# A two-layer decoder on one core: order of ScalarE's copies and exponentials, row groups for two small matmuls, and a four-way rotary exchange

## The diff under test

ScalarE copies both transposed halves of a unit's probabilities ahead of both exponentials of the next unit (before, one exponential stood ahead of the first copy and one between the two). Scores of a unit are four products of 64 rows and 256 columns: a row half of Q and K holds four key heads with both rotary halves, and the two row halves write different banks. Kbd is half as wide. The rotary halves lie 32 partitions apart, so that the exchange is four copies of 32 partitions where it was two of 64. In step F1 the second rank-16 operand stands also in rows 32 to 47, and the products of the two banks alternate between the two row groups; step Z copies z twice. The weights, the own-head mask and the sign are laid out to match.

```diff
-                pool.tensor_tensor(Kbd[:, r % 2, :].rearrange("p (g k) -> p g k", g=8),
-                                   KT[:, b * SEQ:(b + 1) * SEQ].unsqueeze(1).to_broadcast([P, 8, SEQ]),
-                                   own_head.unsqueeze(2).to_broadcast([P, 8, SEQ]),
+                pool.tensor_tensor(Kbd[:, r % 2, 0:256].rearrange("p (g k) -> p g k", g=4),
+                                   KT[:, b * SEQ:(b + 1) * SEQ].unsqueeze(1).to_broadcast([P, 4, SEQ]),
+                                   own_head.unsqueeze(2).to_broadcast([P, 4, SEQ]),
                                    ALU.mult).then_inc(s_kbd, 1)
...
+            def swap_quarters(r, u, n):
+                if r >= 2:
+                    act.wait_ge(s_rope, r - 1)
+                for at, of in ((0, 32), (32, 0), (64, 96), (96, 64)):
+                    ins = act.activation(SW[at:at + 32, r % 2, 0:n], bank("pp", u)[of:of + 32, 0:n], ACT.Copy)
+                return ins
...
-                    act.activation(zT[:, st.group * GT:(st.group + 1) * GT], bank("pp", u)[0:RANK, :],
-                                   ACT.Copy).then_inc(by_act["pp"], 1)
+                    cols = slice(st.group * GT, (st.group + 1) * GT)
+                    act.activation(zT[0][:, cols], bank("pp", u)[0:RANK, :], ACT.Copy)
+                    act.activation(zT[1][:, cols], bank("pp", u)[0:RANK, :], ACT.Copy).then_inc(by_act["pp"], 1)
...
-                    swap_halves(st.rope, st.q, 512).then_inc(by_act["pp"], 1)
+                    swap_quarters(st.rope, st.q, 512).then_inc(by_act["pp"], 1)
                     act.wait_ge(full["pp"], st.kv.n + 1)
-                    swap_halves(st.rope + 1, st.kv, P)
+                    swap_quarters(st.rope + 1, st.kv, P)
...
-                    exponential(unit, 0)
                     if unit.exp_late:
                         late = unit
                     else:
+                        exponential(unit, 0)
                         exponential(unit, 1)
                 if st.kind == "T":
...
                         act.activation(dst, src, ACT.Copy).then_inc(by_act["tr"], 1)
-                        if late:
-                            exponential(late, 1)
-                            late = None
+                    if late:
+                        exponential(late, 0)
+                        exponential(late, 1)
+                        late = None
...
+                    if task.kind == HD16:
+                        pe.wait_ge(s_kbd, unit.kbd + 1)
+                        ps = [take("sc", u) for u in st.sc]
+                        for i in range(2):
+                            for t in range(2):
+                                rows = slice(64 * t, 64 * t + 64)
+                                ins = pe.matmul(ps[t][:, 256 * i:256 * i + 256], QT[rows, unit.i, 2 * i:2 * i + 2, :],
+                                                Kbd[rows, unit.kbd % 2, 0:256], start=True, stop=True)
+                                if i:
+                                    ins.then_inc(full["sc"], 1)
+                        continue
...
-                    for i2, u in enumerate(st.sc):
-                        ps = take("sc", u)
-                        for e in range(2):
-                            at = task.group * GT + (2 * i2 + e) * P
-                            ins = pe.matmul(ps[:, e * ROW:(e + 1) * ROW], zT[:, at:at + P],
-                                            c2_sb[:, sub * ROW:(sub + 1) * ROW], start=True, stop=True)
-                        ins.then_inc(full["sc"], 1)
+                    ps = [take("sc", u) for u in st.sc]
+                    for e in range(2):
+                        for r in range(2):
+                            at = task.group * GT + (2 * r + e) * P
+                            ins = pe.matmul(ps[r][:, e * ROW:(e + 1) * ROW], zT[r][:, at:at + P],
+                                            c2_sb[r][:, sub * ROW:(sub + 1) * ROW], start=True, stop=True)
+                            if e:
+                                ins.then_inc(full["sc"], 1)
```

More of the change, by code:

```diff
@@ L509, in part @@
             return ap.rearrange("p (a b) -> p a b", a=shape[0]) if len(shape) == 2 else ap
-        own_head = part(8)
+        own_head = part(4)
         masked = part(1)
@@ L535, in decoder_kernel @@
         VBf = VB[:, :, :].rearrange("p a n -> p (a n)")
-        zT = AUX[0:RANK, 0:TOK]
+        zT = [AUX[32 * r:32 * r + RANK, 0:TOK] for r in range(2)]
         chosen = QTf[:, 0:1024].bitcast(BF16).rearrange("p (r i n) -> p r i n", r=2, i=TILES)
@@ L545, in decoder_kernel @@
         c1_sb = Ef[:, 128:192].rearrange("p (c n) -> p c n", c=KC)
-        c2_sb = Ef[0:RANK, 192:192 + INTER]
+        c2_sb = [Ef[32 * r:32 * r + RANK, 192:192 + INTER] for r in range(2)]
         silu = PTf.rearrange("p (r c n) -> p r c n", r=2, c=2)
@@ L807, in _ @@
                     sp.dma_start(c1_sb, c1T.rearrange("(c p) n -> p c n", p=P)).then_inc(s_fc, 16)
-                    sp.dma_start(c2_sb, c2T).then_inc(s_fc, 16)
+                    for r in range(2):
+                        sp.dma_start(c2_sb[r], c2T).then_inc(s_fc, 16)
                 done = None
@@ L1013, in _ @@
                             src = bank("tr", u)[:, :]
+                        elif unit.task.kind == HD16:
+                            dst = PT[:, unit.n % 2, i * 512:(i + 1) * 512].rearrange("p (b h q) -> p h b q", b=2, h=2)
+                            src = bank("tr", u)[:, :].rearrange("p (h b q) -> p h b q", h=2, b=2)
                         else:
@@ L1166, in _ @@
                     dve.tensor_copy(ident_b, ident[:, :]).then_inc(s_fcb, 1)
-                    dve.wait_ge(s_fc, 48)
+                    dve.wait_ge(s_fc, 64)
                     dve.tensor_copy(ties, ties_f).then_inc(s_fcb, 1)
@@ L1422, in _ @@
                         pe.wait_ge(s_rope, unit.rope_done)
+                    if task.kind == HD16:
[9 more added lines that the diff above has]
+                        continue
                     for i, u in enumerate(st.sc):
                         ps = take("sc", u)
[L1425 to L1430, removed]
+                        if task.kind == CROSS0:
                             for b in range(GB):
@@ L1506, in _ @@
                 if st.kind == "Z":
-                    pe.wait_ge(s_fc, 48)
+                    pe.wait_ge(s_fc, 64)
                     pe.wait_ge(s_fcb, 2)
@@ L1586, in constants @@
     c["causal"] = np.where(np.arange(SEQ)[None, :] > (p % SEQ)[:, None], np.float32(FUTURE), np.float32(0))
-    c["own_head"] = (((p % 64) // 8)[:, None] == np.arange(8)[None, :]).astype(np.float32)
+    c["own_head"] = (((p % 32) // 8)[:, None] == np.arange(4)[None, :]).astype(np.float32)
     c["iota"] = (p[:, None] + P * np.arange(4)[None, :]).astype(np.float32)
@@ L1595, in constants @@
     cos, sin = tables(SEQ, 16)
-    sign = np.where(p < 64, -1, 1).astype(np.float32)
+    sign = np.where(p % 64 < 32, -1, 1).astype(np.float32)
     c["rope16"] = np.stack([cos.T[p % 8], sin.T[p % 8] * sign[:, None]], 1).astype(np.float32)
@@ L1622, in by_half @@
     def by_half(w, heads):
-        w = w.reshape(DIM, 8, heads // 8, 2, 8)
-        return w.transpose(0, 2, 3, 1, 4).reshape(DIM, heads * 16)
+        w = w.reshape(DIM, 2, 4, heads // 8, 2, 8)
+        return w.transpose(0, 3, 1, 4, 2, 5).reshape(DIM, heads * 16)
     def out_rows(w):
```

## The computation

```python
# self-attention, both layers (H = 32, Hkv = 8, dh = 16)
q = rope((x @ Wq).heads(32)); k = rope((x @ Wk).heads(8)); v = (x @ Wv).heads(8)
attn = softmax(where(causal, q @ k.T / sqrt(16), -inf))
x = layernorm(x + (attn @ v) @ Wo)
# feed-forward of layer 0 (RANK = 16, 56 blocks of 32)
inter = xf @ c1_w.T @ c2_w.T
idx = argmax(inter.reshape(B * T, 56, 32), axis=-1) + arange(0, 1792, 32)
h = relu(einsum('bkm,bm->bk', w1[idx], xf))
x = layernorm(x + einsum('bk,bkm->bm', h, w2t[idx]))
```

## The kernel as it stood

| what | value |
|---|---|
| median of 3 runs (lowest to highest) | 3858.37 us (3856.16 to 3859.7) |
| the profiled execution, time | 3857.21 us |
| its span in the trace | 3855.4 us |
| TensorE matmuls, busy | 3691.8 us (96%) |
| VectorE busy | 2028.7 us (53%) |
| ScalarE busy | 951.4 us (25%) |
| GpSimd busy | 942.0 us (24%) |
| mean granted TensorE clock | 0.987 of full speed |
| 2300 to 2400 us (stage 3): TensorE, VectorE, ScalarE busy | 90.46, 85.07, 48.79 us |
| 1000 to 1500 us (stage 1): TensorE, VectorE, ScalarE busy | 500.00, 140.77, 132.47 us |

### Its profile

The page is one execution under the profiler, slowest core; times in us unless marked ns, Lnnn a source line. Parts: engine busy times, 40 slices in busy tenths (PEclk is TensorE's granted clock), DMA queues, the critical chain, the costliest instruction groups (busy, mean ns, idle before and its releaser), DMA issues. The chain is left out here.

```text
span 3855.4 us, 38601 instructions
## 1 busy us (share of the span) xinstructions
PE 3691.8 (96%) x14365; PEld 2028.6 (53%) x14392; DVE 2028.7 (53%) x3331; ACT 951.4 (25%) x1946; POOL 942.0 (24%) x844
## 2 busy tenths in 40 slices
PE   7898999999999999999999988899999999999998
PEld 5554555555555555544444555556665655444443
DVE  6885322322322322333444578845554356999995
ACT  3443322222222222211000144422222322000000
POOL 4454433333333333300000145401011010000000
PEclk9999999999999999999999999999999999999999
DMA  4000000000000000100000100010000000111111
GB/s 174 28 1 21 18 23 6 28 1 28 1 28 28 1 28 1 28 19 11 12 22 11 48 1 12 1 48 12 21 12 27 6 6 17 31 35 33 33 27 44
DMA packets 83542, 89.63 MB, mean 23 GB/s; under 512 B 28304, under 2 KB 59408, under 8 KB 82720
## 3 DMA queue, kind: packets, MB, share of 16 engines
q1 hardware_dynamic: 83360, 87.16, 7.4%
HBM read 82.96 MB, written 4.19 MB: 23 GB/s over the span
## 5 line engine op out<-in xcount | busy, mean ns | idle before, releaser
L1364 PE MATMUL pp<-HT,W 128*128 128x512 f32 (+2 forms) x3904 | 1330.1, 493 | 29.4 <-DMA HT<-x_T 13.9
L1364 PEld LDWEIGHTS pp<-HT,W 128*128 128x128 f32 (+1 forms) x3904 | 632.4, 191 | 626.4 <-issue 609.0
L1364 PE MATMUL ou<-W,OT 128*128 128x512 f32 x1920 | 852.2, 595 | 10.4 <-DVE X L1279 9.6
L1364 PEld LDWEIGHTS ou<-W,OT 128*128 128x128 f32 x1920 | 355.0, 190 | 436.8 <-issue 399.8
L902 POOL TENSOR_TENSOR E<-E,small 128x512 f32<-128x512 f32 x256 | 264.4, 1054 | 1104.6 <-DVE small L1262 1104.6
L1279 DVE TENSOR_TENSOR X<-X,ou 128x512 f32<-128x512 f32 x448 | 303.3, 680 | 433.7 <-PE ou L1364 433.1
L874 POOL TENSOR_TENSOR SW<-SW,AUX 128x512 f32<-128x512 f32 x160 | 203.4, 1271 | 553.3 <-ACT SW L933 553.2
L1190 DVE TENSOR_TENSOR QT<-pp,AUX 128x512 f32<-128x512 f32 x128 | 88.5, 691 | 427.1 <-ACT SW L933 427.1
L941 ACT ACTIVATE E<-E 128x512 f32<-128x512 f32 x256 | 161.2, 630 | 613.9 <-DVE E L1252 352.0
L932 ACT ACTIVATE SW<-pp 64x512 f32<-64x512 f32 x224 | 122.6, 547 | 731.3 <-PE pp L1364 730.3
L1364 PEld LDWEIGHTS pp<-W,HT 128*128 128x128 f32 x2304 | 267.4, 192 | 17.0 <-issue 15.8
(11 more groups left out here) (103 smaller groups left out, 3711.0 us busy)
## 6 DMA issues: line engine op xcount, KB each, us to landing
W<-cross_q SPq DMA_DIRECT2D x8, 1024.0 KB, 5.5
W<-cross_o SPq DMA_DIRECT2D x8, 1024.0 KB, 8.5
HT<-x_T SPq DMA_DIRECT2D x4, 1024.0 KB, 11.8
X<-x_tok SPq DMA_DIRECT2D x4, 1024.0 KB, 15.0
HT<-ctx_T SPq DMA_DIRECT2D x4, 1024.0 KB, 15.8
HT<-ctx_T SPq DMA_DIRECT2D x16, 256.0 KB, 4.6
out<-X SPq DMA_DIRECT2D x4, 1024.0 KB, 4.3
W<-w1T SPq DMA_DIRECT2D x7, 512.0 KB, 4.1
```

The source lines that it names most:

```text
L1364: ins = pe.matmul(ps, lhsT, rhs, start=i == 0, stop=i == len(pairs) - 1)
```

## Timing with the edit

Run time stayed within half a per cent, down by 0.19%.

The changed kernel takes 3852.51 us (median of 11 runs, 3848.21 to 3853.03), the kernel before 3858.37 us beside it; the ratio is 0.9981, 95% interval 0.9972 to 0.9990. The forecast was 3804 us, between 3775 and 3833. The span of the profiled execution goes from 3855.4 to 3846.6 us (the changed kernel's profiled execution, at 3848.41 us, was among its shorter ones).

What follows compares the result with a forecast made beforehand. TensorE was taken to bound stage 2 and, with VectorE close behind, the two self-attention stages. Stage 2's 24 us plus a net 30 us in both self-attention stages made 54 us, giving 3804 us, range 3775 to 3833.

Steps and rivals of the forecast that it cites:

- the price of the exchange: Self-attention stages: extra copies about 1.7 us a quarter, some 0.6 us hidden; VectorE's wait grows about 0.7 us a quarter.
- ScalarE would reach the exchange earlier: Self-attention stages: ScalarE comes to the exchange's copies earlier, which hides some 0.6 us of about 1.7 us a quarter.
- The shorter scores: Self-attention stages: score products of the 64 units fall from 142.8 us to 73 us on TensorE.
- VectorE would not follow all of it: Self-attention stages: some 130 us of TensorE is freed, but VectorE gains less, net 15 us a stage.
- VectorE's whole wait for scores: Stage 3: VectorE's 24.1 us of waiting for scores in 290 us should go; the same taken for both self-attention stages.
- The rank-16 products by row groups: Stage 2: 224 products fall from 55.7 us to 32 us on TensorE, 24 us won whole.
- The values' wait for the probabilities' copies: Self-attention stages: TensorE's 60.8 us wait mostly goes, since both copies no longer stand behind an exponential.

## Review

### Why the prediction was wrong

**The main cause.** The kernel became only 6 us faster because the four-way rotary exchange cost 46 us, and the shorter score products for which it was made brought nothing. With the exchange put back to two copies alone the kernel took 3806.5 us where the changed one takes 3852.5 us. (That kernel leaves out part of the computation, since it exchanges other halves than the rotary embedding needs; the work of its engines is otherwise the same.) With the old scores and the old exchange together, and nothing left out, it took 3802.5 us.

**The failed step: the price of the exchange.** The prediction took about 1.7 us of extra copies a quarter (two of 0.59 us, two shorter) and let 0.7 us of them reach VectorE, 18 to 20 us in both stages. Its own working gives more: it called 0.6 us of the 1.7 us hidden, which leaves 1.1 us a quarter, or 35 us over 32 quarters, and it has no reason for the other 0.4 us. Measured are 46 us, 1.4 us a quarter. VectorE's two waits behind the exchange show it too: over the whole span they came to 67.0 us before, 113.8 us in the changed kernel and 70.7 us with the exchange put back to two copies. The copies' own lengths were right (2 x 589 + 2 x 269 ns = 1.7 us); what failed was the step that hid most of them. It supposed that ScalarE would reach the exchange earlier. But in most quarters ScalarE does not set that start: in the order of time it stands idle for 1.7 us until TensorE's projection is done, then copies for 3.5 us while VectorE waits 3.3 us, and from 2190 to 2490 us it waited for the projection ahead of 10 of 14 exchanges. The projection stands behind the transposes, and these behind GpSimd's division, which waits for VectorE's own sums.

**The narrow copies too.** With the queries' wide exchange alone back to two copies the kernel took 3820.3 us: the wide copies account for 32 us, the keys' narrow ones for 14 us. Each is most of its copies' own time over 32 quarters (2 x 589 ns x 32 = 38 us; 2 x 269 ns x 32 = 17 us).

**What the prediction left out: the clock.** TensorE's granted clock, a mix of its levels 1.2 and 2.4 GHz, fell from 0.91 and 0.98 of full speed to 0.86 and 0.91 in two stretches of stage 3, and the projection's products took 175.4 us instead of 152.7 us. With needless products ahead of TensorE's waits for the division, and all the copies kept, the clock came to 0.93 and 1.00 and the kernel took 3836.9 us, 16 us less. Some of the loss is thus paid through the clock; that this 16 us and the copies' direct cost add up to the 46 us was not shown.

**The shorter scores.** They took 65 us off the score products (142.8 to 77.9 us busy) where 70 us was forecast, and the prediction also said that VectorE would not follow all of it. It followed none: with two-copy exchange, scores by row halves took 3806.5 us and scores by whole rows 3802.5 us. TensorE's saved time became waits, for GpSimd's division above all (49.7 us in the changed kernel, 3.6 us before; with two-copy exchange 36.7 us by row halves and 20.1 us by whole rows).

**The gain in the self-attention stages.** The prediction let VectorE's whole wait for scores go, 24 us a stage or 48 us. The trace of before has 43.9 us of it in both stages together, and 17.6 us stayed in the changed kernel, so that 26 us went. The times agree: with the exchange by two copies the kernel was 51.5 us under before, of which stage 2 gave 22.8 us, so about 29 us was there to be had, not 48. It comes from the order of copies and exponentials and not from shorter scores: with the new order and the old scores and exchange the wait for scores was also 17.6 us and the gain 33 us, reckoned in the same way, and with the old order alone put back the wait was 53.0 us and the changed kernel became 24 us slower.

**What was right.** The rank-16 products by row groups: 24 us forecast, 22.9 us measured between the first and the last of them, in a stage where TensorE is busy 95 to 100% of the time. The values' wait for the probabilities' copies went as forecast, from 60.8 to 7.7 us.

So the sum was not 24 + 48 - 18 = 54 us but 23 + 29 - 46 = 6 us. The 29 us is what is left of the 51.5 us and not a separate measurement.

**What stays open.** That the added copies cost 46 us is shown by runs. Why they do, that a relay through division, transposes and projection sets the pace, is read from the trace and not shown by a run: the run that put the projection ahead of the transposes moved the probabilities' copies behind the exchange on ScalarE, made the values wait up to 9.3 us for them, and took 3911.7 us.

### What to carry to other kernels

When a faster form of one operation asks for a rearrangement elsewhere, price the rearrangement first, at its full length, unless the trace shows that its engine starts it earlier than the next one needs it; idle time of that engine is no proof, since it may be waiting for the same relay. An engine that is busy 90% of a stretch need not be its bound: here VectorE was at 85% and hands work back to TensorE, and the time taken off TensorE's scores turned into waits. Of three changes made together, two (the order on ScalarE and the rank-16 products) were worth 55 us, and the third (the shorter scores with their exchange) took 50 us back, which only runs of single parts show.

### What the runs showed of the hardware that was not expected

Adding 76 us of needless products made the kernel 16 us faster. They stood ahead of TensorE's wait for the division, which fell from 49.7 to 19.0 us; the granted clock of two stage 3 stretches rose from 0.86 and 0.91 to 0.93 and 1.00, and the real products became shorter (projection 305 to 282 ns each, transposes 293 to 274 ns).

A copy by ScalarE out of PSUM took as long for 32 partitions as for 64 (589 against 593 ns at 512 columns, 269 against 273 ns at 128), so that a rearrangement in twice as many pieces took twice the time.
